# Message rests kept in PSUM banks, and the product of one-hots and degree parts moved behind the second tile's one-hots

## What was changed

The rest of a message is written to a PSUM bank in place of an SBUF buffer: in the relational pass both halves use `work[1]`, in the agg pass `work[2]` and `work[3]`, and there the messages themselves are in `work[0]` and `work[1]`. Since both halves of the relational pass now share one bank, VectorE waits for the third part of the half before, by `onehot_ready`, which begins one higher in that pass, and so does TensorE's wait on it. `hi_parts` is formed after the one-hots of the half's second tile, ahead of the rest, in place of behind the key comparisons.

```diff
--- before.py
+++ after.py
@@ -277,6 +277,12 @@
         work = [ps(f"work{i}", [P, BANK]) for i in range(4)]
         banks = [acc[:, i * BANK:(i + 1) * BANK] for i in range(ACC_BANKS)] + [w[:, :] for w in work]
         assert ACC_BANKS == 4 and MAIN == 6
+
+        def rows_in(bank):
+            return bank[:, :].rearrange("p (t d) -> p t d", t=H)
+
+        msg_agg = [rows_in(work[h]) for h in range(2)]
+        rest_in = {"rel": [rows_in(work[1])] * 2, "agg": [rows_in(work[2 + h]) for h in range(2)]}
         table_banks = [*banks[0:ACC_BANKS], *banks[ACC_BANKS + 2:]]
 
 
@@ -637,14 +643,14 @@
                             source = rows[h]
                         else:
                             act.wait_ge(msg_ready[key], it * 2 + h + 1)
-                            source = msg[h]
+                            source = msg_agg[h]
                         if index is not None:
                             act.wait_ge(gathered[key][h], (it + 1) * (16 * H))
                             if not last:
                                 copy_indices(index, it + 1, h, idx_copied[key])
                         act.activation(parts[h][:, :, 0:D], source[:, :, :], ACT.Copy).then_inc(part1_ready[key], 1)
                         act.wait_ge(rest_ready[key], it * 2 + h + 1)
-                        act.activation(parts[h][:, :, D:2 * D], rest[h][:, :, :], ACT.Copy).then_inc(part2_ready[key], 1)
+                        act.activation(parts[h][:, :, D:2 * D], rest_in[key][h], ACT.Copy).then_inc(part2_ready[key], 1)
 
                 with act.Fori(0, IT - 1) as it:
                     step(it, False)
@@ -772,7 +778,7 @@
                         _, at = nc.values_load_multi_w_load_instructions(
                             block_at[0:1, bass.ds(it * (2 * H) + h * H, H)], engines=[PE_ENGINE], min_val=0, max_val=NB - 1,
                             skip_runtime_bounds_check_because="a node's block, below NB")
-                        pe.wait_ge(onehot_ready[key], it * 2 + h + 1)
+                        pe.wait_ge(onehot_ready[key], it * 2 + h + (2 if key == "rel" else 1))
                         for u in range(H):
                             there = acc[:, bass.ds(at[u] * D, 2 * D)]
                             n, what = counted(it, h * H + u)
@@ -1137,13 +1143,15 @@
             def split_rest(key, it, h, source):
 
                 dve.wait_ge(part1_ready[key], it * 2 + h + 1)
-                return dve.tensor_tensor(rest[h][:, :, :], source[:, :, :], parts[h][:, :, 0:D], ALU.subtract
+                if key == "rel":
+                    dve.wait_ge(onehot_ready[key], it * 2 + h + 1)
+                return dve.tensor_tensor(rest_in[key][h], source[:, :, :], parts[h][:, :, 0:D], ALU.subtract
                                          ).then_inc(rest_ready[key], 1)
 
             def split_last(key, it, h):
 
                 dve.wait_ge(part2_ready[key], it * 2 + h + 1)
-                return dve.tensor_tensor(parts[h][:, :, 2 * D:3 * D], rest[h][:, :, :], parts[h][:, :, D:2 * D],
+                return dve.tensor_tensor(parts[h][:, :, 2 * D:3 * D], rest_in[key][h], parts[h][:, :, D:2 * D],
                                          ALU.subtract)
 
             def make_messages(key, weight):
@@ -1151,6 +1159,7 @@
                 if key == "rel":
                     dve.sem_inc(rows_free[key], 2)
                     dve.sem_inc(keys_read, 2)
+                    dve.sem_inc(onehot_ready[key], 1)
 
                 with dve.Fori(0, IT) as it:
                     for h in range(2):
@@ -1161,8 +1170,8 @@
                             take_dups(it, h)
                             source = rows[h]
                         else:
-                            source = msg[h]
-                            dve.tensor_tensor(msg[h][:, :, :], edge_rows[:, cols, :],
+                            source = msg_agg[h]
+                            dve.tensor_tensor(msg_agg[h], edge_rows[:, cols, :],
                                               weight[:, cols].unsqueeze(2).to_broadcast([P, H, D]), ALU.mult
                                               ).then_inc(msg_ready[key], 1)
                         if key == "rel":
@@ -1175,6 +1184,12 @@
                             dve.tensor_scalar(onehot[h][:, u, :], iota_bf[:, :], col_local[:, col], None, ALU.is_equal)
                             if key == "rel":
                                 dve.tensor_scalar(onehot_lo[h][:, u, :], iota_bf[:, 0:P], col_lo[:, col], None, ALU.is_equal)
+                            if key == "rel" and u == 1:
+                                dve.wait_ge(hi_ready, it * 2 + h + 1)
+                                dve.tensor_tensor(hi_parts[h].rearrange("p t (k b) -> p t k b", k=3),
+                                                  onehot_hi[h].unsqueeze(2).to_broadcast([P, H, 3, NB]),
+                                                  degree_parts[:, cols, :].unsqueeze(3).to_broadcast([P, H, 3, NB]),
+                                                  ALU.mult)
                             if u == H // 2 - 1:
                                 split_rest(key, it, h, source)
                                 if key == "rel":
@@ -1187,10 +1202,6 @@
                                 o = dve.tensor_scalar(eq[h][:, u, :], key_ring[h][:, u * P:(u + 1) * P], col_key[:, col], None,
                                                       ALU.is_equal)
                             o.then_inc(keys_read, 1)
-                            dve.wait_ge(hi_ready, it * 2 + h + 1)
-                            dve.tensor_tensor(hi_parts[h].rearrange("p t (k b) -> p t k b", k=3),
-                                              onehot_hi[h].unsqueeze(2).to_broadcast([P, H, 3, NB]),
-                                              degree_parts[:, cols, :].unsqueeze(3).to_broadcast([P, H, 3, NB]), ALU.mult)
                         split_last(key, it, h).then_inc(onehot_ready[key], 1)
 
             S = acc[:, 0:NB * D].rearrange("p (b d) -> p b d", b=NB)
```

## The computation

```
def _L0_gnn_ref(features, weight_r, src, dst, etype):
    hw = jnp.einsum('nd,rdf->rnf', features, weight_r)
    msg = hw[etype, src] / deg[dst][:, None]
    M = jax.ops.segment_sum(msg, dst, num_segments=N)
...
def _L1_gnn_ref(feat, W_attn, b_attn, w_out, src, dst):
    ...
    z = jax.ops.segment_sum(alpha[:, None] * h_src, dst, num_segments=N)
...
deg = jax.ops.segment_sum(edge_weight, src, num_segments=n)
```

## The kernel as it stood

| | |
|---|---|
| time, median of 3 runs | 2911.96 us (2909.46 to 2915.76) |
| the profiled execution's own time; its span | 2913.05 us; 2911.1 us |
| relational pass, 400 to 640 us: PE, DVE, POOL, ACT busy | 112.92, 124.79, 144.14, 24.45 us of 240 |
| TensorE clock granted there | 0.50 |
| agg pass, 2100 to 2200 us: PE, DVE, POOL busy | 84.60, 55.54, 0.00 us of 100 |
| L1140 (rest) and L1146 (third part), 200 to 800 us | 682 and 679 ns each |
| L1191 (`hi_parts`), 200 to 800 us | 771 ns each |
| L1371 (a sum of PSUM and SBUF operands), whole span | 691 ns each |

### Its profile

The page is one execution under the profiler, slowest core; times in us unless marked ns, Lnnn a source line. Parts: engine busy times, 40 slices in busy tenths (PEclk is TensorE's granted clock), DMA queues, the critical chain, the costliest instruction groups (busy, mean ns, idle before and its releaser), DMA issues.

```text
span 2911.1 us, 41835 instructions
## 1 busy us (share of the span) xinstructions
PE 1458.6 (50%) x12585; PEld 999.9 (34%) x12595; DVE 926.8 (32%) x2741; ACT 338.6 (12%) x625; POOL 1288.0 (44%) x1278
## 2 busy tenths in 40 slices
PE   3444544444425455545541001000688867785899
PEld 2333433434313343334431000000566643333554
DVE  5454545545542222222220002000455550003233
ACT  2000100101001111111110000000112110001232
POOL 2666656566465666666567777776000000000000
PEclk7555555555555555555555555555555559998899
DMA  5344344343202222222220000000000038884775
GB/s 175 105 139 131 109 126 133 110 132 106 57 17 70 59 59 62 62 62 62 62 62 8 1 0 1 0 1 0 0 0 0 0 129 331 314 334 155 230 252 176
DMA packets 159761, 278.78 MB, mean 96 GB/s; under 512 B 44399, under 2 KB 94635, under 8 KB 153323
## 3 DMA queue, kind: packets, MB, share of 16 engines
q1 hardware_dynamic: 119658, 236.94, 23.6%
q0 software_dynamic: 40064, 41.32, 6.2%
HBM read 221.87 MB, written 56.29 MB: 96 GB/s over the span
## 4 chain that ended last, share of the span: by engine, by line
PE 35%; issue 33%; another core or an unknown queue 12%; DVE 11%; DMA 6%; DVEq 1%; POOL 1%; ACT 1%; SPq 0%; POOLq 0%
PE work L814 11%; PE acc L783 9%; DMA big<-pairs_by_src 4%; PE acc L1050 3%; PE work L1064 3%; PE acc L823 3%; PE work L823 2%; PE acc L786 2%; DVE hot_ring L1175 2%; DVE big L1187 2%; DVE hot_ring L1177 2%; POOL row_ring L578 1%; DVE rest L1140 1%; DVE hot_ring L1191 1%
## 5 line engine op out<-in xcount | busy, mean ns | idle before, releaser
L783 PE MATMUL acc<-part_ring,hot_ring 128*128 128x64 bf16 x4992 | 538.7, 236 | 546.0 <-issue 449.0
L578 POOL DMA_INDIRECT row_ring<-relation_rows,idx_ring x416 | 447.3, 1075 | 314.0 <-issue 172.2
L783 PEld LDWEIGHTS acc<-part_ring,hot_ring 128*128 128x128 bf16 x4992 | 319.8, 116 | 634.4 <-issue 603.7
L578 POOL DMA_INDIRECT row_ring<-attention_rows,idx_ring x416 | 408.1, 981 | 268.2 <-issue 124.6
L814 PE MATMUL work<-attend_mem,hot_ring 128*128 x2496 | 357.6, 230 | 336.4 <-issue 317.4
L589 POOL DMA_INDIRECT pairs_by_src<-dup_val,idx_by_src x416 | 422.1, 1015 | 162.5 <-issue 134.9
L814 PEld LDWEIGHTS work<-attend_mem,hot_ring 128*128 128x128 bf16 x2496 | 258.1, 104 | 435.2 <-issue 384.5
L1175 DVE TENSOR_SCALAR hot_ring<-iota_bf,col_local 128x256 bf16<-128x256 bf16 x832 | 214.6, 290 | 16.1 <-DVE rest L1140 11.6
L1371 DVE TENSOR_TENSOR msg<-work,row_ring 128x512 f32<-128x512 f32 x52 | 35.9, 691 | 554.2 <-remote 411.8
L786 PE MATMUL acc<-ones_bf,hot_ring 128*128 128x1 bf16 x832 | 157.2, 189 | 53.9 <-issue 53.9
L786 PE MATMUL acc<-stage_mem,hot_ring 128*128 x832 | 156.2, 188 | 55.8 <-issue 55.8
(11 more groups left out here) (274 smaller groups left out, 1670.5 us busy)
## 6 DMA issues: line engine op xcount, KB each, us to landing
big<-pairs_by_src SPq DMA_DIRECT2D x50, 1536.0 KB, 9.4
pairs_by_src<-zeros SPq DMA_DIRECT2D x25, 1792.0 KB
big<-pairs_by_src SPq DMA_DIRECT2D x42, 1024.0 KB, 5.1
big<-key_rows SPq DMA_DIRECT2D x52, 512.0 KB
hot_ring<-local_rows SPq DMA_DIRECT2D x52, 256.0 KB
big<-pairs_by_src SPq DMA_DIRECT2D x10, 1280.0 KB, 8.1
row_ring<-relation_rows,idx_ring POOLq DMA_INDIRECT x416
pairs_by_src<-dup_val,idx_by_src POOLq DMA_INDIRECT x416
```

Source lines behind the costliest of these rows:

```text
L578: pool.indirect_dma_start(ring[h][:, u, 0:width], None, table, bass.IndirectOffsetOnAxis(ap=idx_ring[h][:, u:u + 1], axis=0),).then_inc(ga ...
L783: m = pe.matmul(there[:, w * D:(w + 1) * D], hot, parts[h][:, u, k * D:(k + 1) * D], start=False, stop=False, skip_group_check=True)
```

## Timing with the edit

Run time went up by 1.6%.

The changed kernel took 2959.39 us (median of 7 runs, 2944.92 to 2966.39) against 2909.0 us (8 runs) before: a ratio of 1.0165, with a 95% interval of 1.0142 to 1.0187. It is slower.

The account below looks back on a forecast made before the run. It took GpSimd's gathers to bound the relational pass: hold-offs of 2.0 us shrink to 0.4, less 0.70 us for `hi_parts`, net 0.9 us times 26 iterations, 23 us saved, giving 2890 us, range 2866 to 2924.

Parts of the forecast that it names:

- Gathers get quicker: Relational pass: gathers held off by VectorE operations with two SBUF operands lose 2.0 us per iteration, shrinking to 0.4.
- The rest comes later: Relational pass: `hi_parts`, 0.70 us, now lies ahead of the rest and so delays the gathers.
- TensorE follows that chain, not sets it: Relational pass: GpSimd's gathers set the 27.9 us iteration; TensorE, slow while they run, only follows; no time was priced.
- The strongest counter-case: Relational pass: hold-off not from SBUF operands, or gathers stretched as much; only 0.70 us times 26 remains, 2930 us.
- The agg pass: Agg pass: TensorE is busy 84.6 of 100 us and VectorE 55.5, so PSUM operands there change no time.

## Afterwards

### Why the prediction was wrong

It forecast 2890 us, and the kernel takes 2959.39 us: 1.65% slower and not 0.7% faster.

**Gathers get quicker: right.** The step said that GpSimd's gathers are held up while VectorE runs an operation with two SBUF operands, and that rests in PSUM and an earlier `hi_parts` would take away most of that. The gathers of the pass went from 1075 to 959 ns each, 48.4 us in sum, or 1.86 us an iteration where 1.6 were forecast; with the rests in PSUM alone they took 1017 ns. The Trainium skill (SBUF — State Buffer, "Who interferes with whom") says that a VectorE instruction with two SBUF inputs contends with a GpSimd instruction that reads SBUF, and that one with at most one SBUF input, outside the 2-port modes, doesn't. The traces agree: the gather at 422.04 us of the changed kernel, which starts beside the third part with its one SBUF input, took 0.95 us, and the one at 522.40 before, beside `hi_parts` and the third part with two each, took 2.17.

**The rest comes later: right in size.** `hi_parts` ahead of the rest was put at 0.70 us a half. After the change the rest starts 2.67 us into a half (417.98 less 415.31), and started 1.98 us into it before (518.35 less 516.37). With the move alone the kernel took 1.0040 of the time before.

**"TensorE follows that chain, not sets it": this is the step that failed.** The prediction closed the loop over GpSimd: sixteen gathers, 2.27 us until VectorE begins a half, 3.5 us to the rest, gathers again. It took for granted that every iteration keeps this form, and put VectorE's wait for TensorE at nothing. Its terms do add up to the 27.9 us of an iteration, but so do those of another loop. VectorE makes a half in 7.4 us (516.37 to 523.75). TensorE takes 20.2 us for it: it begins at 523.9, its matmuls come slowly while gathers run and the last is at 536.75, and its increment is seen only at 544.04, 2.0 us behind the last gather. Only then does VectorE start the half after the next, at 544.27. The kernel before:

```profile
536.75 0.21 PE L791 MATMUL work<-big 128*128 x1
544.27 0.18 DVE L1133 TENSOR_REDUCE dup_val<-work 128x24 f32 x1 [13.10 <-remote]
```

So the 2.27 us behind the gathers are a wait for TensorE, and TensorE's increment can also come at another place in the round and let VectorE wait a second time, which the sum had no term for. Where the form held, the saving did come in: with the rests in PSUM alone, pairs of halves that follow one another came 27.1 us apart in place of 27.8. That TensorE's stretch hangs on the gathers is shown with half of the gathers left out and the other engines' work unchanged: the pass fell from 763.7 to 442.5 us.

**The main cause of the loss: the loop fell out of step, from two halves in 27.9 us to three in 45.4.** Before, the second half of each pair starts right behind the first (523.85 behind 523.75), so its rest is formed, and its row buffer is free, while the first eight gathers still run; they go on as a run of sixteen. It could start there because TensorE's increment was seen at 523.72, inside the gather that VectorE had held up. After the change no gather is held up there: VectorE ends a half at 422.69 and waits until 431.34 for TensorE's increment, whose matmul was at 421.66; eight gathers ran from 419.51 to 429.22 meanwhile. So the next rest comes only at 434.01, GpSimd stands idle 6.31 us, and the run has ended after eight. Each of the fifteen groups of three halves carries one such wait. A half takes 15.14 us in such a group and 13.95 in a pair, 1.19 more; times 52 that is 62 us. The pass lost 51.8, as it isn't made up of groups of three alone, and the kernel 51.6 in span.

**The loss takes both parts of the change, though the rests alone already disturb the loop.** Rests in PSUM alone are 1.0018 of the time before, which is no difference; the move of `hi_parts` alone is 1.0040; both are 1.0165. With the rests in PSUM alone there are already seven groups of three, and the quicker pairs between them make up for them. With the move alone there is none: the increment mostly comes just ahead of the gathers (matmul ended at 415.52, first gather at 416.05).

**That the missing gap between gathers broke the step is shown with GpSimd alone.** With the change kept and GpSimd pausing 1.75 us in each half, ahead of its third gather, the kernel took 2910.7 us, 1.0053 of its time before (2893.53 us on that chip). Twelve increments whose matmul ended 2.3 to 2.4 us into a run were seen there 0.6 or 0.7 us late, in the pause; the seven such increments of the changed kernel were 9.2 or 9.3 us late. The changed kernel's own trace has the same: nine matmuls ended a half 1.8 to 1.9 us into a run, seven increments were 9.7 us late, and the two that fell into an idle stretch of 2.23 us between two gathers were seen at once and kept their pair. With the same pause ahead of the first gather the kernel took 2923.82 us, 1.0033 of its time before (2914.33 us on that chip).

**What stays open.** I had argued that the gap must lie inside the run of gathers, where the increment falls. The pause ahead of the run did as much, so a gap at that place is one way to keep the step and not the only one: setting the gathers later against TensorE may do it too, as five increments were then seen 3.1 to 4.7 us late and not 9. With the rests in PSUM alone a third gather of 1.56 us in place of 0.95 was not always enough of a gap. Open is also why TensorE is slow and its increments are held back while gathers run, and whether GpSimd's issuing or the transfers do it; no run separates the two.

**The strongest counter-case named the right side for the wrong reason.** It supposed that the gathers would not get shorter, and priced the rest that comes 0.70 us later, times 26, at 2930 us. The loss was 1.65%, some 48 us at the 2909 us before, and it came although the gathers did shrink.

**The agg pass: right.** Nothing was expected of it, and in 100 us of it TensorE is busy 84.61 us after and 84.60 before.

### What to carry to other kernels

Before pricing a shorter transfer or hold-up, find the loop that closes. That its terms add up to the period is needed but doesn't settle it: here two loops did. Look at each stretch of it that is a wait, follow the semaphore that ended it, and ask what else could end later in that place once the timing moves. An engine that runs slowly while another is busy can set the pace although it looks like a follower. In a double-buffered ring, look at which buffer comes free before the current run ends: a shift of a microsecond can cost a whole wait per round. A neutral time can hide a gain and a loss that cancel, so look at the period in the trace too, and time two edits that are each neutral together as well.

### What the runs showed of the hardware

- While GpSimd issues indirect DMAs back to back (0.95 us each, one every 1.25 us), TensorE issues fast for some tiles and then slowly: a tile of ten matmuls went from 0.68 us to 7.6 us (423.37 to 431.01), and was fast again 1.8 us after the last gather (429.22), all at a granted clock of 0.50, which is the lower of its two levels, 1.2 GHz.
- An increment of TensorE's that falls into such a run is often seen only about 2 us after the run ends: at 431.1 for a matmul of 421.66 and gathers until 429.22, and at 385.9 for a half ended at 376.3 and gathers until 384.1. In a gap of the run it is seen: in idle stretches of 2.23 us at once (466.75 and 677.62 in the changed kernel), in GpSimd's pauses and in gathers that VectorE held up 0.6 to 2.5 us late. With the pause ahead of the first gather some were seen with no gap, 3.1 to 4.7 us late. VectorE's own increment got through in such a run: TensorE began half 23 at 422.83, with VectorE's third part ended at 422.69.
- A VectorE tensor_tensor with two SBUF operands held up the start of an indirect DMA on GpSimd: with `hi_parts` and the third part behind one another the third gather took 2.17 us in place of 0.95 in 22 of 26 runs; with only `hi_parts` of that form there (the rests in PSUM alone) it took 1.56, with only the third part there (the move alone) 1.47. A gather that was already 0.51 us old when `hi_parts` began (439.32 and 439.83 in the changed kernel) took 0.96.
- An iota of 1024 int16 numbers on GpSimd took 1.00 us, and eight of VectorE's comparisons (128x128, f32 in, bf16 out) beside it 3.02 us in place of 1.64.
- A rest written to PSUM takes VectorE 709 ns against 682, and ScalarE reads it in 597 ns against 630.
